# Attention scores on four 32-row tiles of TensorE at once, with a new set of PSUM banks and operand layout

## The diff under test

Scores: the 72 rows become three passes of 24 rows that accumulate in one bank. Partitions 0 to 31 and 32 to 63 (lanes 0 and 1) hold the operands for the exponentials, with one row more for the maximum; lanes 2 and 3 those for the maxima. `held` is the operand that a lane loads as weights or keeps the same in all three passes; `moved` has the three portions. A step now has 24 score matmuls, in six rounds of four lanes. All eight banks are taken by scores (0 to 3 exponentials, 4 to 7 maxima), so each step's context goes to a bank of the first four that is free, is copied out by ScalarE, and summed by GpSimd.

Operand rows: every head's rows come from DRAM scratch in portions (ten DMAs for the maxima, four for the exponentials). All programs are written out. In the prologue the order of transposes, projections and rotation is changed, the bias is added to x instead of v, and matmuls on a constant tile (`spin`) are put in.

```diff
-ROWS = BLOCK * SPLITS
-SHIFT_ROW = ROWS
-ROWS_E = ROWS + SPLITS
+LANE = 32
+SHIFT_ROW = BLOCK
+ROWS_E = BLOCK + 1
+def exp_bank(k, half, lane):
+    return 1 + 2 * half if lane else 2 * ((k + half) % 2)
+def exp_slot(k, half, lane):
+    return 3 * half if half == lane else 1 + (k + half) % 2
+def key_tile(g, half, lane):
+    return NT // 2 * lane + 2 * g + half
+def context_bank(k, last):
+    return SPARE if last and k > LONE else 2 * (k % 2)
...
-        qk_q = sb("qk_q", [P, 2, S], BF16)
-        qk_k = sb("qk_k", [P, 2, S], BF16)
+        held = sb("held", [P, 2, S], BF16)
+        moved = sb("moved", [P, 2, SPLITS * S], BF16)
...
@@ TensorE @@
+            def spin(count):
+                for _ in range(count):
+                    mm(ps[:, 3, :], warm[:, 0:P], warm[:], start=True, stop=True)
+            pe.wait_ge(warm_ok, 1)
+            spin(10)
...
+            def max_pass(mu, half, g):
+                b = mu // NT % 2
+                for lane in (2, 3):
+                    row = LANE * lane
+                    ins = mm(ps[:, MB + 2 * half + lane - 2, :], held[row:row + BLOCK, b, mu % NT * P:(mu % NT + 1) * P],
+                             lanes_m(b)[row:row + BLOCK, g, half * BANK:(half + 1) * BANK], start=(g == 0), stop=(g == SPLITS - 1))
+                    if g == SPLITS - 1:
+                        ins.then_inc(m_full, 1)
...
             def pair(p, first=False, last=False):
...
-                        mm(ps[:, exp_bank(q, last), :], qk_k[0:ROWS_E, b, kt * P:(kt + 1) * P],
-                           qk_q[0:ROWS_E, b, j * BANK:(j + 1) * BANK], start=True, stop=True).then_inc(s_full, 1)
-                        if do_max:
-                            score(PAIR * p + mu, mu, i)
+                    for half in range(2):
+                        if not first or k > 0:
+                            pe.wait_ge(p_done, NB * step - 1 + half)
+                        for part in range(SPLITS):
+                            for lane in (half, 1 - half):
+                                if (half == 1 and lane == 0 and part == 0 and (not first or k > 1)
+                                        and not (last and k > LONE + 1)):
+                                    pe.wait_ge(ev_done, step - 1)
+                                kt = key_tile(g, half, lane)
+                                row = LANE * lane
+                                ins = mm(ps[:, exp_bank(k, half, lane), :],
+                                         held[row:row + ROWS_E, b, kt * P:(kt + 1) * P],
+                                         lanes_e(b)[row:row + ROWS_E, j, part, :],
+                                         start=(part == 0), stop=(part == SPLITS - 1))
+                                if part == SPLITS - 1:
+                                    ins.then_inc(s_full[lane], 1)
+                            if do_max:
+                                if part == 0:
+                                    pair_free(PAIR * p + mu, half)
+                                max_pass(mu, half, part)
...
@@ ScalarE @@
+            def evacuate(p, k, issued, bank, first):
+                act.wait_ge(pv_done, issued)
+                if g == 0:
...
+                    out = acc[:, ul % 2, :]
+                else:
...
+                    out = pv_part[:, (ul + g - 1) % 2, :]
+                nc.scalar.copy(out, ps[:, bank, 0:P]).then_inc(ev_done, 1)
...
@@ GpSimd @@
+            def add_part(unit, e, i):
+                pool.wait_ge(ev_done, UNIT * unit + i + 2)
...
+                nc.gpsimd.tensor_tensor(acc[:, e, :], acc[:, e, :], pv_part[:, (e + i) % 2, :],
+                                        ALU.add).then_inc(add_ok, 1)
...
@@ SyncE @@
+            def max_rows(h, b):
+                for lane in (2, 3):
+                    keys_moved(k_dram, head_columns(h), b, lane, heads_m[b])
+                    for n in range(NB):
+                        query_held(q_dram, head_columns(h), b, lane, n, heads_m[b])
+            def exp_rows(h, b, lane):
+                keys_held(k_dram, head_columns(h), b, lane, heads_e[b])
+                query_moved(q_dram, head_columns(h), b, lane, 0, NB, heads_e[b])
...
-            with sp.Fori(1, H // 2 - 1) as p:
+            for p in range(1, H // 2 - 1):
                 pair(p)
```

More of the change, by code:

```diff
@@ L40 @@
 PRO = 7
+SPIN = 2
 PQ = PAIR * NB
[L42 to L45, removed]
+MB = 4
+SPARE = 7
+LONE = PAIR - PRO
 PSLOTS = 16
+HALF = S // 2
+ADDS = UNIT - 1
 SHIFT = TPB * 16
-SET = 2 * SPLITS * 16
+SET_M = 10 * 16
+SET_E = 4 * 16
 POOL_REST = (0, 1, 2, 5, 6, 7)
@@ L186, in adaln_block @@
         v_ok = sem("v_ok")
-        vg_ok = sem("vg_ok")
+        xb_ok = sem("xb_ok")
         vh_ok = sem("vh_ok")
-        split_out = sem("split_out")
         keys0 = sem("keys0")
-        query0 = sem("query0")
-        query0_rest = sem("query0_rest")
-        heads = [sem("heads_even"), sem("heads_odd")]
+        keys0_held = sem("keys0_held")
+        query0 = [sem(f"query0_{n}") for n in range(NB)]
+        query0_moved = [sem(f"query0_moved{n}") for n in range(NB)]
+        scratch = sem("scratch")
+        heads_m = [sem("heads_m_even"), sem("heads_m_odd")]
+        heads_e = [sem("heads_e_even"), sem("heads_e_odd")]
         shift = [sem("shift_even"), sem("shift_odd")]
-        s_full = sem("s_full")
+        s_full = [sem("s_full_lane0"), sem("s_full_lane1")]
         p_done = sem("p_done")
@@ L258, in first_queries @@
[L258 to L287, removed]
+            def stay(lane):
+                return slice(LANE * lane, LANE * lane + BLOCK)
@@ L306, in _, with first_queries, query_out @@
-            sp.dma_start(rank_sb[:], rank).then_inc(f_in, 16)
+                    sp.dma_start(rows[:, :, cc, :],
+                                 mTs[32 * cc:32 * cc + 2 * SPLITS * TPB, e, :]).then_inc(shift[e], 16)
+            def first_queries(n):
+                split_done(NB + n)
+                for lane in (2, 3):
+                    query_held(parts_q, first_head, 0, lane, n, query0[n])
+            def query_out(n):
+                sp.dma_start(q_dram[:, n], parts_q[:, n]).then_inc(scratch, 16)
@@ new lines, in _ @@
+            first_head = slice(0, HD)
+            sp.wait_ge(pad_ok, 4)
+            for lane in (2, 3):
+                split_done(2 * lane - 3)
+                keys_moved(parts_k, first_head, 0, lane, keys0)
+            first_queries(0)
+            for lane in (0, 1):
+                keys_held(parts_k, first_head, 0, lane, keys0_held)
+            for lane in (0, 1):
+                query_moved(parts_q, first_head, 0, lane, 0, 1, query0_moved[0])
+            first_queries(1)
+            sp.dma_start(k_dram, parts_k[:]).then_inc(scratch, 16)
@@ new lines, in _, with expert_weights @@
+            first_queries(2)
+            query_out(0)
+            query_out(1)
+            first_queries(3)
+            query_out(2)
+            query_out(3)
+            shift_rows(0, 0)
+            for n in range(1, NB):
+                for lane in (0, 1):
+                    query_moved(parts_q, first_head, 0, lane, n, 1, query0_moved[n])
+            sp.wait_ge(scratch, 16 * (NB + 1))
+            def expert_weights():
+                sp.dma_start(wd_sb[:], wd.rearrange("e i d -> i e d")).then_inc(wd_in, 16)
+                sp.dma_start(wg_sb[:], wg.rearrange("e d i -> d e i")).then_inc(f_in, 16)
+                sp.dma_start(wu_sb[:], wu.rearrange("e d i -> d e i")).then_inc(f_in, 16)
+                sp.dma_start(wr_sb[:], wr).then_inc(f_in, 16)
+                sp.dma_start(temp_sb[:, 0:1], temp.rearrange("(a b) -> a b", a=1).broadcast_to([P, 1])).then_inc(f_in, 16)
+                sp.dma_start(rank_sb[:], rank).then_inc(f_in, 16)
@@ L319, in _ @@
+                    if first and ul == NB + 2:
+                        expert_weights()
             pair(0, first=True)
-            with sp.Fori(1, H // 2 - 1) as p:
+            for p in range(1, H // 2 - 1):
                 pair(p)
@@ L429, in add_context @@
                 nc.gpsimd.tensor_tensor(xs, xs, ctx_n[:], ALU.add).then_inc(x1_ok, 1)
[L431 to L437, removed]
+            pool.wait_ge(v_ok, NB)
             head_values(0, 0)
@@ L441, in _, with scale_down @@
             head_values(1, 1)
-            pool.wait_ge(wd_in, 16)
-            for e in range(E):
-                nc.gpsimd.tensor_tensor(wd_sb[:, e, :], wd_sb[:, e, :], gate[:, 1, :], ALU.mult).then_inc(wd_ok, 1)
+            pool.wait_ge(wvg_ok, 2)
+            pool.wait_ge(z_ok, NT // 2)
+            pool.wait_ge(za_ok, NT // 2)
+            for n in range(NB):
+                t = slice(n * TPB, (n + 1) * TPB)
+                nc.gpsimd.tensor_tensor(x_sb[:, t, :], x_sb[:, t, :],
+                                        bv_all[:].unsqueeze(1).broadcast_to([P, TPB, D]), ALU.add).then_inc(xb_ok, 1)
+            pool.wait_ge(xb_ok, NB)
+            def scale_down():
+                pool.wait_ge(wd_in, 16)
+                for e in range(E):
```

(134 more changed lines are left out.)

179 lines of the change are left out of this document (87 added, 92 removed).

## The program it belongs to

```python
h = layernorm(x) * (1 + ca) + sa
q, k, v = (h @ W + b for W, b in ...)          # [1, 2048, 128], 16 heads, HD = 8
q, k = rope(q), rope(k)
probs = softmax(einsum('bhqd,bhkd->bhqk', q, k) / sqrt(8))
x = x + ga * einsum('bhqk,bhkd->bhqd', probs, v)
h = layernorm(x) * (1 + cb) + sb
w = routing_weights(h)                          # [tokens, 8]
x = x + gb * sum_e w[e] * ((silu(h @ Wg[e]) * (h @ Wu[e])) @ Wd[e])
```

## Where the time went without the edit

| what | value |
|---|---|
| median of 3 runs | 903.39 us |
| the profiled execution's own time | 900.6 us |
| its span in the trace | 898.8 us |
| mean granted TensorE clock | 0.98 |
| PE (matmuls) busy | 866.2 us (96%) |
| DVE (VectorE) busy | 758.3 us (84%) |
| ACT (ScalarE) busy | 573.4 us (64%) |
| POOL (GpSimd) busy | 126.2 us (14%) |
| DMA | 20.82 MB, mean 23 GB/s |
| the chain of work that ended last | PE 90%, DVE 5% |

### One profiled run, no edit

The page is one execution under the profiler, slowest core; times in us unless marked ns, Lnnn a source line. Parts: engine busy times, 40 slices in busy tenths (PEclk is TensorE's granted clock), DMA queues, the critical chain, the costliest instruction groups (busy, mean ns, idle before and its releaser), DMA issues.

```text
span 898.8 us, 27199 instructions
## 1 busy us (share of the span) xinstructions
PE 866.2 (96%) x10772; PEld 465.8 (52%) x10772; DVE 758.3 (84%) x1146; ACT 573.4 (64%) x1100; POOL 126.2 (14%) x458
## 2 busy tenths in 40 slices
PE   5789999999999999999999999999999999999897
PEld 3334555555555555555555555555555555565464
DVE  6886888888888888888888888888888888868866
ACT  3425777777777777777777777777777777752221
POOL 4632111111111111111111111111111111210000
PEclk9867999999999999999999999999999999999999
DMA  5342010101010101010101010100010100000000
GB/s 173 86 115 66 2 29 2 29 2 29 2 29 2 29 2 29 2 28 2 28 2 29 2 28 2 28 2 28 2 28 2 28 3 2 3 2 0 13 13 24
DMA packets 21054, 20.82 MB, mean 23 GB/s; under 512 B 6054, under 2 KB 17640, under 8 KB 20952
## 3 DMA queue, kind: packets, MB, share of 16 engines
q1 hardware_dynamic: 19796, 18.56, 7.4%
q10 hardware_dynamic: 1156, 0.72, 0.3%
HBM read 14.30 MB, written 4.19 MB: 21 GB/s over the span
## 4 chain that ended last, share of the span: by engine, by line
PE 90%; DVE 5%; issue 1%; ACT 1%; DMA 1%; POOL 1%; SPq 0%; ACTq 0%; POOLq 0%; DVEq 0%
PE ps L1025 29%; PE ps L1066 28%; PE ps L994 25%; PE ps L1112 2%; PE ps L1098 2%; PE ps L1099 2%; PE ps L942 1%; DVE o_sb L878 1%; DVE m_part L685 1%; DMA w_sb<-in_L_attn_Wk_dram 0%; PE ps L951 0%; PE ps L932 0%; ACT hT L500 0%; POOL probs L370 0%; SPq L296 0%
## 5 line engine op out<-in xcount | busy, mean ns | idle before, releaser
L685 DVE TENSOR_REDUCE m_part<-ps 128x1 f32<-128x1024 f32 x512 | 606.9, 1217 | 87.8 <-PE ps L994 87.0
L555 ACT ACTIVATE probs<-ps 128x512 f32<-128x512 f32 x1024 | 529.7, 602 | 213.9 <-PE ps L1066 213.8
L994 PE MATMUL ps<-qk_k,qk_q 72*128 72x512 bf16 x1024 | 393.6, 388 | 3.0 <-DVE m_part L685 2.4
L1066 PE MATMUL ps<-qk_q,qk_k 75*128 75x512 bf16 x1024 | 390.4, 385 | 0.9 <-DMA qk_q<-mTs 0.9
L1025 PE MATMUL ps<-probs,v_head 128*32 128x128 f32 x8192 | 278.4, 277 | 0.0
L1025 PEld LDWEIGHTS ps<-probs,v_head 128*32 128x32 f32 x8192 | 209.1, 110 | 109.5 <-ACT probs L555 79.9
L1066 PEld LDWEIGHTS ps<-qk_q,qk_k 75*128 75x128 bf16 x1024 | 100.2, 98 | 147.6 <-issue 52.4
L994 PEld LDWEIGHTS ps<-qk_k,qk_q 72*128 72x128 bf16 x1024 | 100.9, 99 | 100.3 <-DVE m_part L685 7.4
L411 POOL TENSOR_TENSOR m_split<-m_max,zeros 128x4 bf16<-128x4 f32 x64 | 12.8, 201 | 564.2 <-DVE m_max L693 564.2
L567 ACT ACTIVATE sg<-ps 128x512 f32<-128x512 f32 x32 | 19.0, 597 | 66.1 <-PE ps L1099 66.0
L1112 PEld LDWEIGHTS ps<-wd_sb,hh 128*128 128x128 f32 x256 | 32.8, 191 | 21.6 <-issue 12.8
(11 more groups left out here) (117 smaller groups left out, 252.4 us busy)
## 6 DMA issues: line engine op xcount, KB each, us to landing
qk_q<-qk_split_scratch SPq DMA_DIRECT2D x45, 96.0 KB
qk_k<-qk_split_scratch SPq DMA_DIRECT2D x45, 96.0 KB
qk_q<-mTs SPq DMA_DIRECT2D x256, 0.8 KB
qk_split_scratch<-parts SPq DMA_DIRECT2D x8, 384.0 KB, 3.7
x_sb<-_attn_hidden_states_dram SPq DMA_DIRECT2D x4, 256.0 KB, 4.6
probs<-in_cos_dram SPq DMA_DIRECT2D x4, 256.0 KB, 7.2
probs<-in_sin_dram SPq DMA_DIRECT2D x4, 256.0 KB, 7.9
out_dram<-o_sb SPq DMA_DIRECT2D x4, 256.0 KB, 2.3
```

Source lines behind the costliest of these rows:

```text
L555: nc.scalar.activation(probs[:, q % PSLOTS, :], ps[:, exp_bank(q, last), :], ACT.Exp, scale=SCALE).then_inc(p_done, 1)
L685: nc.vector.tensor_reduce(m_part[:, mu // UNIT % 2, mu % UNIT, half:half + 1], ps[:, bank:bank + 2, :].rearrange("p a n -> p (a n)"), AX_X ...
L994: mm(ps[:, MB + i, :], qk_q[0:ROWS, b, mu % NT * P:(mu % NT + 1) * P], qk_k[0:ROWS, b, i * BANK:(i + 1) * BANK], start=True, stop=True).th ...
L1066: mm(ps[:, exp_bank(q, last), :], qk_k[0:ROWS_E, b, kt * P:(kt + 1) * P], qk_q[0:ROWS_E, b, j * BANK:(j + 1) * BANK], start=True, stop=Tru ...
```

## Forecast, written ahead of the run

The prediction took TensorE to bound the old loop and VectorE the new one: 903 us, less 51 for shorter steps, plus 6 for late operand rows, less 5 in the prologue, gives 853 us, range 828 to 900 us.

## Measured

Faster: a run takes 7.4% less time than it did.

| what | before | after |
|---|---|---|
| median | 902.43 us (4 runs) | 835.63 us (4 runs, 832.73 to 837.85) |
| span in the trace | 898.8 us | 830.9 us |
| first context starts at | 69.1 us | 62.1 us |
| one step in the middle of the loop | 2.86 us | 2.58 to 2.67 us |

The ratio is 0.9256 (95% interval 0.9212 to 0.9299): the change makes the kernel 67 us faster; 853 us were predicted. The median of the kernel before has one run more here than in its own table.

The account below looks back on a forecast made before the run.

Parts of the forecast that it names:

- The round: Attention loop, TensorE: one round of four fully overlapping lanes costs 0.23 us, 0.25 us allowed; six rounds replace eight score matmuls.
- The feared weight loads: Score rounds: 24 loads at 98 ns don't overlap between lanes, step 3.36 us, about 1031 us; slower by over 0.5%: chance 0.13.
- The bound after the change: Attention loop: VectorE keeps 2.51 us of work a step and becomes the bound; with waiting, 2.66 us a step.
- a guess of 0.15 us for handing over: Attention loop: waiting added to each step because three nearly equally busy engines hand over through few banks.
- The other terms of work: Attention loop, per step: TensorE 2.4 us, 2.5 with the allowance; VectorE 2.51; ScalarE 2.3, including 0.25 for its added copy.
- Late operand rows: Attention loop: a head's rows, now about twice the bytes, arrive late and lose 6 us of the saving.
- The prologue: Ahead of the loop, 60 to 75 us: matmuls on constants may keep the clock up from 0.50, saving about 5 us.
- step: Attention loop: each step falls from 2.86 to 2.66 us, saving 0.20 x 256 = 51 us.

## Looking back

### Why the time fell by more than was predicted

**The main cause.** In the old loop TensorE set the step of 2.86 us: eight score matmuls at 0.218 us, 1.01 us of context and 0.1 us of hand-over between them. The change puts the scores on four 32-row lanes, and the 24 matmuls run as six rounds of 0.215 us, 1.29 us. The step fell to 2.604 us in the mean, 0.253 us less in each of 246 steps, 62.2 of the 67.9 us of span. Two runs pin it on TensorE's time: with two rounds added to the six and nothing else changed, the changed kernel took 900.33 us and its step was 2.85 us; and the old kernel, in its old banks, with 0.43 us of matmul columns left out of each step, took 831.89 us. So the new banks are the price of the lanes, not a source of the gain.

**The round: right.** The forecast was 0.23 us a round if four lanes overlap fully, and 0.25 us was allowed. Measured are 0.215 us, with lane starts 0.01 us apart. The 0.23 us were an eighth of 1.85 us, in which the hand-over to the context is counted too; a score matmul alone was 0.218 us. The Trainium skill, page TensorE: Matmul & The Clock Gate, section Part 3 (Packing small matmuls), says that matmuls in distinct row groups run at the same time, and gives 3.07x as measured for four tiles with 512 columns. The trace agrees on the overlap but not on the factor: a score matmul of 512 columns took 0.218 us back to back before (six of them in 1.31 us), so 24 of them at 3.07x would take 1.70 us, where six rounds take 1.29; in this steady stream the factor is 4 x 0.218 / 0.215 = 4.1, no less than the number of lanes. This takes a matmul of 24 rows alone to cost what one of 72 rows did, which no run here timed.

**The feared weight loads: absent.** The way to a slower kernel was that 24 loads of 98 ns come one after the other, 2.35 us a step. The loads still show 92 ns each, but four fit into each round of 0.215 us, so they overlap each other and the matmuls.

**The bound after the change: the step that failed.** The prediction said that VectorE, with 2.51 us of work, becomes the bound, with 0.15 us of waiting on top, 2.66 us. VectorE is indeed 97% busy, but with its reductions halved (busy for 189 instead of 314 us of the same 325) the mean step stayed at 2.60 us and the kernel took 831.53 us. That the forecast step lay within 0.06 us of the measured one is in part luck: the wrong engine's work and a guess of 0.15 us for handing over came near the length of a chain that the prediction did not name.

What holds the step is a chain through TensorE and ScalarE. All eight banks have scores, so the context takes the bank of the step's first exponential and must wait for it. The context stands ahead of the next step's scores in TensorE's order, and those release the next first exponential: 0.65 us from exponential to context, 1.01 to the scores and 0.91 to the next exponential, 2.58 us in two thirds of the steps. In the other third the scores start 1.07 us after the context, 2.61 us in all: they wait 0.06 us longer, for the step's third exponential, whose bank they take. With the first exponential half as wide (the step's four then take 1.85 instead of 2.07 us) and VectorE's reductions halved, the kernel took 793.46 us and the step 2.42 us; with the last exponential halved instead, which takes as much from ScalarE, 838.0 us and 2.58 us (at an equal granted clock of 0.987, 792.77 against 837.19 us). The page TensorEngine Tiling (Array Packing) of the Trainium skill, section Gotcha 1: PSUM Pressure, says that different row tiles write to different PSUM banks and can't use one at the same time. The kernel obeys it: the four lanes of a round write to four banks, two such sets fill all eight, and none is left for the context. No run here put two lanes into one bank. Since VectorE needs 2.51 us, freeing the chain alone could save at most about 0.09 us a step, some 23 us, and less where the third exponential then holds the step, which it already does in a third of them; that is an estimate, no kernel of this study tried it with the full reductions. The other terms of work were near: TensorE needs 2.41 us (2.4 forecast), VectorE 2.52 (2.51), and ScalarE's copy took 0.30 us instead of 0.25.

**Late operand rows: a term too many.** 6 us were set aside for each head's rows, 31 MB of DMA now instead of 21. No wait of TensorE for them appears in 75 to 730 us, and all but two of the 246 steps (2.9 us) stay within 2.57 to 2.67 us.

**The prologue: right way, too small.** 5 us were expected, from the clock. In the two traces the first context starts 7.0 us sooner, and the next two intervals are 4.3 us shorter, 11.3 us in all. The granted clock of 0 to 60 us is 0.97 instead of 0.86, and that of 60 to 75 us full (2.4 GHz) instead of 0.50 (1.2 GHz); ahead of it TensorE now runs matmuls on a constant in its waits. All five kernels here with the new prologue had 1.00 in 57 to 75 us, the three with the old one 0.50 to 0.63. But the clock of 0 to 60 us varies between executions (0.89 to 0.97 in the five, 0.86 to 0.88 in the three), and so does the gain: the first context starts at 61.3 to 65.4 us in the five traces and at 67.7 to 70.2 us in the three. The 7.0 us are those of one pair. How much of the 7.0 us is due to these matmuls and how much to the new order was not tried.

**The end of the loop: not foreseen.** In the last seven steps, with the maxima done, the old kernel issued four score matmuls and took 1.98 us for one of them; the new one still issues six rounds, half empty, and takes 2.54 us for the same one. Over seven steps (16.4 against 21.0 us) that is 4.6 us lost, and 1.0 us more is lost behind the loop.

By terms (step, operand rows, prologue, end of the loop): forecast -51 + 6 - 5 + 0 = -50 us, measured -62.2 + 0 - 11.3 + 5.6 = -67.9 us of span. Of the 18 us of miss, 11 lie in a step taken as 2.66 instead of 2.60 us and 6 in rows that came in time; the 6 us more from the prologue and the 6 us lost at the end of the loop cancel.

### What to carry to other kernels

An engine that is 97% busy need not be the bound: follow one step of the loop round, from event to event, and see if the durations add up to the step; here the ring of first exponential, context and next scores did, to 0.01 us, and halving VectorE's work left the mean step as it was. Here matmuls of 24 and 25 contraction rows were worth packing into four row lanes even though it tripled their number, with work for all four lanes and a bank for each; where half of the lanes went idle, at the end of this loop, the packed form was the slower one. To find out which of two instructions of an engine is on such a ring, shorten each by the same amount in turn, and compare executions with the same granted clock: here executions of one and the same kernel differed by 5 us between a clock of 0.994 and of 0.987.

### What the hardware showed that was not expected

Four matmuls of 24 and 25 rows with 512 columns in distinct row groups cost 0.215 to 0.217 us a round, the same as one matmul of 72 or 75 rows (0.218 us), through six and through eight rounds in a row, with four weight loads of 92 ns for each round. ScalarE's copy of 128 columns from PSUM took 297 ns against 602 ns for an exponential of 512 columns: a quarter of the columns for half of the time.
